# Loading gate/up's first operands during the output projection, and quantising x every three steps

**Trace summary.** One profiled execution on the slowest core, in us unless ns is written; L12 is line 12 of the kernel. 1 busy time (PEld: TensorE's weight loads), 2 busy tenths in 40 slices (PEclk: granted clock), 3 DMA queues, 4 the chain that ended last, 5 costly groups with the idle time before them and its releaser, 6 DMA issues.

```text
span 6554.4 us, 79523 instructions; the slowest of 8 cores (6530.3 to 6554.4 us)
## 1 busy us (share of the span) xinstructions
PE 6215.6 (95%) x30601; PEld 2926.1 (45%) x30601; DVE 3471.2 (53%) x4424; ACT 1388.9 (21%) x2070; POOL 95.3 (1%) x108
## 2 busy tenths in 40 slices
PE   8989999699999999999879997999999999699998
PEld 3444554444444444444334443444444444344443
DVE  5012122877877777777632222666666666553431
ACT  4335656500000000000021011222222222212100
POOL 0000000000000000000000000000000000000000
PEclk9999999799999999999989998999999999799999
DMA  6679999476676677676564435233343322687865
GB/s 163 181 228 320 331 330 311 148 192 182 170 186 183 171 178 191 166 185 188 144 165 111 100 86 177 100 126 129 116 155 135 128 91 90 195 240 231 243 181 150
DMA packets 350179, 1162.88 MB, mean 177 GB/s; under 512 B 25456, under 2 KB 115568, under 8 KB 293744
## 3 DMA queue, kind: packets, MB, share of 16 engines
q1 hardware_dynamic: 330992, 1090.68, 54.8%
q0 software_dynamic: 14208, 50.34, 4.8%
q10 hardware_dynamic: 4608, 16.78, 0.6%
HBM read 937.50 MB, written 236.98 MB: 179 GB/s over the span
## 4 chain that ended last, share of the span: by engine, by line
PE 80%; DMA 13%; DVE 3%; ACT 2%; issue 1%; SPq 1%; another core or an unknown queue 1%; DVEq 0%; ACTq 0%; POOL 0%; POOLq 0%
PE pb L656 24%; PE pb L691 11%; PE pb L589 10%; PE pb L590 10%; PE pb L591 10%; DMA sm_in<-wf 8%; PE pb L632 3%; PE pb L631 3%; PE pb L633 3%; DMA dw<-wdc_s 1%; PE pb L521 1%; PE pb L522 1%; PE pb L523 1%; DMA gm_in<-wf 1%; DMA xs<-xp 1%
## 5 line engine op out<-in xcount | busy, mean ns | idle before, releaser
L656 PE MATMUL pb<-gw,ga 128*128 128x512 fp8e4 x7168 | 1549.0, 379 | 33.6 <-DMA gw<-wgc_s 33.6
L589 PE MATMUL pb<-S,qkv_hi 128*128 128x512 bf16 x3072 | 1165.0, 379 | 9.7 <-DVE qkv_lo L861 9.7
L590 PE MATMUL pb<-S,qkv_hi 128*128 128x512 bf16 x3072 | 1165.0, 379 | 0.0
L591 PE MATMUL pb<-S,qkv_lo 128*128 128x512 bf16 x3072 | 1164.9, 379 | 0.0
L656 PEld LDWEIGHTS pb<-gw,ga 128*128 128x128 bf16 x7168 | 701.7, 98 | 880.6 <-issue 36.0
L691 PE MATMUL pb<-dw,ds 128*128 128x512 fp8e4 x3584 | 815.4, 387 | 60.5 <-DMA dw<-wdc_s 32.8
L691 PEld LDWEIGHTS pb<-dw,ds 128*128 128x128 bf16 x3584 | 350.5, 99 | 481.1 <-issue 98.7
L589 PEld LDWEIGHTS pb<-S,qkv_hi 128*128 128x128 bf16 x3072 | 300.7, 98 | 372.7 <-issue 10.7
L551 PE MATMUL pb<-uh,wt_h 128*128 128x512 bf16 (+3 forms) x1280 | 439.9, 348 | 27.4 <-DVE wt_l L764 19.2
L591 PEld LDWEIGHTS pb<-S,qkv_lo 128*128 128x128 bf16 x3072 | 300.7, 98 | 362.9 <-issue 0.8
L590 PEld LDWEIGHTS pb<-S,qkv_hi 128*128 128x128 bf16 x3072 | 300.7, 98 | 362.7 <-issue 0.6
(11 more groups left out here) (131 smaller groups left out, 5977.1 us busy)
## 6 DMA issues: line engine op xcount, KB each, us to landing
q_in<-wf SPq DMA_DIRECT2D x192, 1024.0 KB, 8.9
sm_in<-wf SPq DMA_DIRECT2D x320, 512.0 KB, 12.8
dw<-wdc_s SPq DMA_DIRECT2D x224, 512.0 KB, 4.6
h_s<-uc SPq DMA_DIRECT2D x64, 1024.0 KB, 4.4
h_in<-h_s SPq DMA_DIRECT2D x128, 512.0 KB, 6.2
gw<-wgc_s SPq DMA_DIRECT2D x16, 3584.0 KB, 17.6
gw<-wuc_s SPq DMA_DIRECT2D x16, 3584.0 KB, 26.6
gm_in<-wf SPq DMA_DIRECT2D x64, 512.0 KB, 4.6
```

What stands on the lines that cost most here:

```text
L589: e.matmul(acc[:, :], qkv_hi[:, wc], S1[:, mv], start=(dt == 0), stop=False)
L590: e.matmul(acc[:, :], qkv_hi[:, wc], S2[:, mv], start=False, stop=False)
L591: last = e.matmul(acc[:, :], qkv_lo[:, wc], S1[:, mv], start=False, stop=(dt == NE - 1))
L656: last = e.matmul(pb[g % 8][:, :], ga[:, a0:a0 + 128], gw[:, w0:w0 + 512], start=(dt == 0), stop=(dt == 7))
```

**Timings so far.**

- time, three runs: 6984.64 us median (6557.03 to 7269.05)
- profiled execution, its own time: 6555.94 us
- its span, slowest core: 6554.4 us (cores 6530.3 to 6554.4)
- TensorE matmuls busy: 6215.6 us (95%)
- VectorE busy: 3471.2 us (53%)
- ScalarE busy: 1388.9 us (21%)
- gate/up matmuls (L656): 1549.0 us
- output projection matmuls (L631, L632, L633): 389.8, 389.9, 389.7 us
- mean granted TensorE clock of the core: 0.974

**Task.**

```python
xn = _layernorm(x)
x = x + _L0_attn_ref(xn, Wq, Wk, Wv, Wo) + _L0_ffn_ref(xn, w_gate, w_up, w_down)

def _L0_attn_ref(x, Wq, Wk, Wv, Wo):
    q, k, v = (jnp.einsum('bsd,ed->bse', x, W) for W in (Wq, Wk, Wv))
    kvt = jnp.cumsum(k * v, axis=-2) * (jnp.sqrt(jnp.float32(2048)) / seq)
    vhat = q * kvt
    return jnp.einsum('bse,fe->bsf', vhat, Wo)

def _L0_ffn_ref(x, w_gate, w_up, w_down):   # each matrix product on quantised x and w
    gate = jax.nn.sigmoid(bitlinear(x, w_gate))
    up = bitlinear(x, w_up)
    return bitlinear(gate * up, w_down)
```

**Modification.** Four things are changed. The buffers of gate/up get addresses of their own, each under a part of the output projection's buffers. SyncE issues the first loads of gate/up during the projection: `ga` of tile pair 0 once step 55 is done, the first gate sums once the last x tile is transposed, the first up sums once step 61 is done. TensorE no longer waits at barrier 5: it signals it, and then waits only for the evictions of the projection (`s_o`, `s_p`). The transposes of x tile tt come after step 3 tt + 2 in the place of step 4 tt + 3; `load_px(1)` and `prepare(1)` come between the pieces of Wo, and `load_vs` has new places among the loads of x.

```diff
--- before.py
+++ after.py
@@ -143,17 +143,22 @@
             ("qb", 2048, F32), ("kb", 2048, F32), ("q_in", 2 * 2048, F32), ("q_out", 2 * 7 * 512, FP8))
         vh = qb.bitcast(BF16)
 
-        wo_hi, wo_lo, vs_sb, wo_in, stage4, px_in, px_r, px_c = lay(
+        wo_hi, wo_lo, vs_sb, stage4, wo_in, px_in, px_r, px_c = lay(
             0, ("wo_hi", 4 * 8192, BF16), ("wo_lo", 4 * 8192, BF16), ("vs_sb", 16384, BF16),
-            ("wo_in", 2 * 1024, F32), ("stage4", 2 * 1024, F32), ("px_in", 2048, F32),
+            ("stage4", 2 * 1024, F32), ("wo_in", 2 * 1024, F32), ("px_in", 2048, F32),
             ("px_r", 2048, BF16), ("px_c", 7 * 1024, BF16))
 
         ws_in = [wo_lo.bitcast(F32)[:, 8192:16384], wo_hi.bitcast(F32)[:, 8192:16384]]
         px_q = px_in.bitcast(BF16)
 
-        ga, gw, gcp, gc, uc = lay(
-            0, ("ga", 4 * 7168, BF16), ("gw", 4 * 28672, FP8), ("gcp", 6 * 512, F32),
-            ("gc", 4 * 512, F32), ("uc", 8 * 512, F32))
+
+
+        up0, ga1, ga2, ga3, gate1, up1, gcp5, ga0, gcp4, uc, gc, gate0, gcp0, gcp1, gcp2, gcp3 = lay(
+            0, ("up0", 28672, FP8), ("ga1", 7168, BF16), ("ga2", 7168, BF16), ("ga3", 7168, BF16),
+            ("gate1", 28672, FP8), ("up1", 28672, FP8), ("gcp5", 512, F32), ("ga0", 7168, BF16),
+            ("gcp4", 512, F32), ("uc", 8 * 512, F32), ("gc", 4 * 512, F32), ("gate0", 28672, FP8),
+            ("gcp0", 512, F32), ("gcp1", 512, F32), ("gcp2", 512, F32), ("gcp3", 512, F32))
+        ga, gw, gcp = (ga0, ga1, ga2, ga3), (gate0, up0, gate1, up1), (gcp0, gcp1, gcp2, gcp3, gcp4, gcp5)
 
         ds, cacc, dw, h_in, h_t, h_q = lay(
             0, ("ds", 8 * 8192, BF16), ("cacc", 4 * 2048, F32), ("dw", 4 * 4096, FP8),
@@ -432,32 +437,39 @@
             load_px(0)
             for n in range(16, 32):
                 load_wo(n)
-            for tt in range(1, NT):
+                if n == 23:
+                    load_px(1)
+            vs_after = {3: 2, 4: 3, 6: 4, 9: 5, 12: 6, 14: 7}
+            for tt in range(2, NT):
                 load_px(tt)
-                if tt == 3:
-                    load_vs(2)
-                    load_vs(3)
-                if tt % 2 == 1 and 5 <= tt <= 11:
-                    load_vs((tt + 3) // 2)
+                if tt in vs_after:
+                    load_vs(vs_after[tt])
             e.wait_ge(v_pc, NPR)
             e.dma_start(out=xc_d[NPR - 1, :, :], in_=px_c[:, :]).then_inc(d_pc, 16)
             e.wait_ge(d_pc, 16 * NPR)
-            barrier(e, 5)
 
             def load_a(hf, p):
-                e.dma_start(out=ga[:, p * 7168:(p + 1) * 7168], in_=xc_d[hf * 4 + p, :, :]
-                            ).then_inc(d_a[p], 16)
+                e.dma_start(out=ga[p][:, :], in_=xc_d[hf * 4 + p, :, :]).then_inc(d_a[p], 16)
+
+            def load_sums(n, w):
+                src, done = ((wgc_d, d_gw), (wuc_d, d_uw))[w]
+                e.dma_start(out=gw[n % 2 * 2 + w][:, :].rearrange("p (d c) -> p d c", c=3584),
+                            in_=src[n % NPC, :, :, :].rearrange("d p c -> p d c")).then_inc(done[n % 2], 16)
 
             def load_gu(n):
                 if n >= 2:
                     e.wait_ge(t_m, 7 * 8 * (n - 1))
-                par, pc = n % 2, n % NPC
-                for w, (src, done) in enumerate(((wgc_d, d_gw), (wuc_d, d_uw))):
-                    e.dma_start(out=bass.AP(gw, (2 * par + w) * 28672, [[4 * 28672, 128], [3584, 8], [1, 3584]]),
-                                in_=src[pc, :, :, :].rearrange("d p c -> p d c")).then_inc(done[par], 16)
-
+                load_sums(n, 0)
+                load_sums(n, 1)
+
+            e.wait_ge(t_o, wo_steps.index((13, 3)) + 1)
             load_a(0, 0)
-            load_gu(0)
+            e.wait_ge(t_p, 2 * NT)
+            e.wait_ge(v_wo, 32)
+            load_sums(0, 0)
+            e.wait_ge(t_o, wo_steps.index((15, 1)) + 1)
+            load_sums(0, 1)
+            barrier(e, 5)
             for p in range(1, 4):
                 load_a(0, p)
             for n in range(2 * NPC):
@@ -632,9 +644,13 @@
                     e.matmul(acc, hi, wo_lo[:, wb:wb + 512], start=False, stop=False)
                     last = e.matmul(acc, lo, wo_hi[:, wb:wb + 512], start=False, stop=(et == NE - 1))
                 last.then_inc(t_o, 1)
-                if step % 4 == 3:
-                    prep_transposes(step // 4)
-            barrier(e, 5)
+                if step % 3 == 2 and step // 3 < NT:
+                    prep_transposes(step // 3)
+
+
+            e.drain().then_inc(bar, 1)
+            e.wait_ge(s_o, 64)
+            e.wait_ge(s_p, 2 * NT)
 
             for n in range(2 * NPC):
                 for p in range(4):
@@ -926,9 +943,9 @@
                 e.scalar_tensor_tensor(out=wo_lo[:, at:at + 1024], in0=wo_source(n),
                                        scalar=0.0, in1=wo_hi[:, at:at + 1024],
                                        op0=ALU.add, op1=ALU.subtract).then_inc(v_wo, 1)
-                if n == 17:
-                    prepare(0)
-            for tt in range(1, NT):
+                if n in (17, 23):
+                    prepare(n // 23)
+            for tt in range(2, NT):
                 if tt % 2 == 0:
                     combine(tt // 2 - 1)
                 prepare(tt)
@@ -1217,10 +1233,10 @@
                     e.wait_ge(d_out[step % 4], 16 * (step // 4))
                 at = step % 4 * 512
                 e.copy(out=stage4[:, at:at + 512], in_=pb[step % 6][:, :]).then_inc(s_o, 1)
-                if step % 4 != 3:
+                if step % 3 != 2 or step // 3 >= NT:
                     continue
 
-                tt = step // 4
+                tt = step // 3
                 if tt % 2 == 0 and tt > 0:
                     e.wait_ge(d_pc, 16 * (tt // 2))
                 to = ((px_c, 2048), (px_r, 0)) if tt % 2 == 0 else ((px_r, 1024), (px_c, 3072))
```

More of the change, by code:

```diff
@@ L653, in tensor_prog @@
                             for dt in range(8):
-                                a0 = p * 7168 + (m - 1) * 1024 + dt * 128
-                                w0 = (n % 2 * 2 + w) * 28672 + dt * 3584 + (m - 1) * 512
-                                last = e.matmul(pb[g % 8][:, :], ga[:, a0:a0 + 128], gw[:, w0:w0 + 512],
+                                a0 = (m - 1) * 1024 + dt * 128
+                                w0 = dt * 3584 + (m - 1) * 512
+                                last = e.matmul(pb[g % 8][:, :], ga[p][:, a0:a0 + 128],
+                                                gw[n % 2 * 2 + w][:, w0:w0 + 512],
                                                 start=(dt == 0), stop=(dt == 7))
@@ L947, in vector_prog @@
                         q = 2 * step + w
-                        a1, a2, a3 = (gcp[:, (q % 2 * 3 + c) * 512:(q % 2 * 3 + c + 1) * 512]
-                                      for c in range(3))
+                        a1, a2, a3 = (gcp[q % 2 * 3 + c][:, :] for c in range(3))
                         to = gc if w == 0 else uc
@@ L1240, in scalar_prog @@
                             e.wait_ge(v_ev, 8 * (q - 2) + 5)
-                        at = (q % 2 * 3 + c) * 512
-                        e.copy(out=gcp[:, at:at + 512], in_=pb[(7 * q + c) % 8][:, :]).then_inc(s_cp, 1)
+                        e.copy(out=gcp[q % 2 * 3 + c][:, :], in_=pb[(7 * q + c) % 8][:, :]).then_inc(s_cp, 1)
                     if w == 0:
```

**Effect.** New time over old: 1.0087, so slower.

| | before | after |
|---|---|---|
| median of all 14 runs | 6625.11 us | 6773.2 us |
| fastest run | 6552.2 us | 6609.21 us |
| ratio of the undisturbed runs | 1 | 1.0087, 95% interval 1.0066 to 1.0109 |
| core 3: span | 6554.4 us | 6591.8 us |
| core 3: first load of the projection to first gate/up matmul | 757.5 us | 814.5 us |

The change makes the kernel 0.9% slower, some 57 us. With the change they are seven runs of the fourteen, 6609.21 to 6641.52 us. Cores 4 to 7 are left out of the profile after, which is read on core 3, as before. The stage that the change touches grew by 57.0 us there; the span grew less, since the stages ahead of it and behind it happened to be 11.6 and 8.0 us shorter.

The account below looks back on a forecast made before the run. TensorE was taken to bound the output projection, transfers its boundary with gate/up. Terms +119 +10 +6 -35 -22 +3 = +81 us on 6556 gave 6637; predicted 6635 us, range 6595 to 6680.

Parts of the forecast that it names:

- waits for tiles 4, 5, 7, 10, 13, 15: In the output projection, TensorE waits for x tiles loaded behind vhat loads: 124 us, less a few, so +119.
- tile 0, wanted a step earlier: In the projection, x tile 0, 0.4 us late before, is wanted a step earlier: 10.4 us more.
- the waits of before (tile 1: 21.8): In the projection, the 22.2 us in two waits for x tiles shrink, tile 1 being loaded earlier: -22.
- restarts behind the waits (lower clock): In the projection, the clock after long stalls adds some 6 us.
- wait for gate sums, and clock behind it: At the projection's boundary with gate/up, a 33.6 us wait and about 1.4 us of lower clock go: -35.
- late start of gate/up's evictions: At the start of gate/up, evictions that start late take back about 3 us of the gain.
- Which tiles wait, and why: x loads stand behind vhat loads awaiting a step's end: tiles 7, 15 without slack; 4, 10 one step; 5, 13 two.
- The size of such a wait: Without slack, TensorE waits the whole 31 us from pair issue to quantised tile; one step of slack 21, two 10.
- The rival outcome: In the projection, vhat loads don't hold x tiles up; stalls little over 8.6 us, kernel about 6550 us; no separate chance given.

**Why the prediction had the sign and the cause, and the wrong size.**

The main cause of the outcome: in the changed kernel six loads of x are issued behind a vhat load that waits for the end of a projection step, and the transposes of those tiles come at once or one or two steps later, so TensorE stands still. With those vhat loads alone moved one place back, the stage, from the first load of Wo to the first gate/up matmul, shortened from 809.2 to 720.1 us, and the kernel took 6525.18 us in one run, where the kernel before took 6563.67 (median of five). The gain of the early gate/up loads was real (with them alone taken back, the stage grew from 809.2 to 838.7 us), but 29.5 us are a third of what the order cost.

The prediction said 6635 us (6595 to 6680), 1.2% slower. Slower was right, by 0.9%, and the runs behind the ratio (6609.21 to 6641.52 us) lie in the range. The median of all fourteen runs, 6773.2 us, lies above it. The sum started from 6556 us, the time of one profiled execution, and neither it nor the range had a term for the spread of the times, though the three known then had a median of 6984.64 us. The terms, on core 3:

| term | predicted | measured |
|---|---|---|
| waits for tiles 4, 5, 7, 10, 13, 15 | +119 | +85.0 |
| tile 0, wanted a step earlier | +10 | +10.3 |
| tile 2 | none | +5.2 |
| the waits of before (tile 1: 21.8) | -22 | -22.2 |
| restarts behind the waits (lower clock) | +6 | +11.4 |
| wait for gate sums, and clock behind it | -35 | -32.4 (the wait alone) |
| late start of gate/up's evictions | +3 | not seen |
| sum | +81 | +57.3 (stage: +57.0) |

- **Which tiles wait, and why.** This held: six tiles behind a vhat load, two with no slack, two with one step, two with two steps. With the vhat loads one place later all six waits were gone.
- **The size of such a wait is the step that failed.** The prediction took 31 us from the issue of the pair of loads (vhat, then x) to the quantised tile, read from one pair on core 3. Of that, 22.7 us were the transfers and 8.6 the quantising. In the changed kernel, on the same core, tile 7's transfers took 14.0 us (3580.69 to 3594.69), and a wait without slack was 22.9 and 23.9 us in the place of 31. The profile before gave reason for a lower figure: core 3, on which the page stands, was the slowest at this, with 20.6 to 22.7 us for tiles 6, 8, 10 and 12, and the mean of its eight cores was 17.3. Core 1, same kernel and same execution, in the timelines of SyncE's queue and VectorE:

```profile
3636.92 1.68 SPq L401 DMA_DIRECT2D vs_sb<-vhat_s  x2
3638.69 3.84 SPq L421 DMA_DIRECT2D px_in<-xm  x1
...
3649.93 1.35 DVE L898 TENSOR_SCALAR px_in<-px_in,tMV,tR 128x2048 f32<-128x2048 f32 x1 [7.33 <-DMA px_in<-xm]
```

  Here the tile is there after 13.0 us. With 17.3 us of transfers a pair is quantised after 25.9, and the six terms, less 10.4 us for each step of slack, come to 93 us, near the 85.0 measured. Five of the six pairs took 14.0 to 14.9 us on core 3 of the changed kernel; tile 4's took 21.3, and it alone waited about as long as forecast (19.8 against 21). Why the same core was faster in the changed kernel stays open.
- **Tile 2** was not in the sum. Its load stands behind the last eight pieces of Wo, and its transposes come three steps earlier than before: it was issued at 3375.4, some 18 us after tile 1 had been transposed, and TensorE waited 5.2 us for it.
- **Clock.** The restarts cost 11.4 us more than before, nearly twice the 6 us worked out from the one at gate/up: behind six waits, of 5.2 to 23.9 us, the transposes ran at 311 to 314 ns each, where 219 is usual (before, behind one wait, of 21.8 us), and the prediction had counted four. Turning the order of the loads gives the same size: 94.9 us of projection saved, 84.1 of them waits, 10.8 the rest.
- **The boundary.** The early loads were to save 35 us here: TensorE waited 1.2 us where it had waited 33.6. The 3 us feared for a late start of gate/up's evictions didn't show: from its first matmul to the first of the down projection, gate/up took 1579.2 us (4073.1 to 5652.3), before 1582.1 (4027.7 to 5609.8), of which by the prediction's estimate some 1.4 us were the start at the lower clock.
- **The rival outcome**, that the vhat load would not hold the x tile up, so that a wait would be little more than 8.6 us, did not come: x tile 7 was issued only behind the vhat load, at the step's end, and was there 14.0 us later.

The Trainium skill (DMA: Bandwidth & Descriptors, "Queues, rings and completion order") says that each DMA engine takes descriptors in the order of its ring. The traces of both kernels agree in that every x tile issued right behind a vhat pair landed at least 2.4 us after it.

**What to carry to other kernels.**

When a cadence is tightened, follow the issuing engine's program once more: a load that waits for the end of a step holds back every load behind it, and what had four steps of slack may have none. Put the transfer whose buffer is free first, and the one that waits for compute behind it. Where a wait is to be sized from a trace, read the same stretch on several cores and take the range from them: the page shows the slowest, and here its 20.6 to 22.7 us stood beside 13.0 to 14.5 on another core.

**What the runs showed that was not expected.**

- The same pair of loads (2 MB of vhat, 1 MB of x) took 13.0 to 14.5 us on core 1 and 20.6 to 22.7 us on core 3 in one execution of the kernel before (tiles 6, 8, 10 and 12). While core 3 waited, its DMA engines moved 139 GB/s in the first 13.1 us at a share of 0.61; in the changed kernel they moved 242 GB/s at 0.84 for 14.1 us. Why is open: no run took the other traffic away. TensorE's standing still is not the reason: beside the pairs of tiles 5 and 13 it worked on, and they took 14.4 and 14.1 us. One difference was not tested. A store of sums to `xc_d` is issued behind the load of an even tile only; all four pairs before are of even tiles, and on cores 0 to 3 of the changed kernel tiles 5, 7, 13 and 15 took 13.1 to 15.2 us, tiles 4 and 10 took 13.1 to 21.3.
- The two parts of the change hardly acted on each other: the early loads gave 29.5 us of stage with either order of the loads, where single cores of one kernel differ by 7 to 18 us.
